# A graph layer's first residual sum kept in PSUM, h turned pair by pair, and two norms scaled on VectorE

## What was changed

`residual1` writes its sum back into the accumulator bank instead of an SBUF tile y1; `moments` and the first operation of `affine1` read it there, and that first operation also writes there. `feed` of a pair's first tile waits for h of that pair (`h_set`) instead of the sum (`y1_set`). `turn_h` of pair 0 stands after feed 1, that of pair 1 after feed 2. `affine1` of pair 0 moves into the loop over hidden tiles (k = 6), the root for it ahead of GpSimd's second `hidden_lo`, and `shifts` behind the statistics of pair 1. The scaling of norms 2 and 3 moves from ScalarE to VectorE as (y - mean) * root, and GpSimd's two offset operations per pair are dropped. `exps` does four Prelu and then four Exp, and `spread_sj` moves from k = 5 to k = 6.

```diff
+        def acc(t):
+            return ps_acc[t // 2][:, t % 2 * D:(t % 2 + 1) * D]
...
-            def offset_of(u_at, pair, mv, rstd, mr, nmr, signal):
...
-                tt(mr[:, s], mv[:, s, 0], rstd[:, s], ALU.mult).then_inc(signal, steps(1, 8))
-                pool.wait_ge(signal, u_at + steps(4 * pair + 3, 8))
-                tt(nmr[:, s], mr[:, s], neg_one[:, s], ALU.mult).then_inc(signal, steps(1, 8))
...
+                if v:
+                    rstd_of(v.at, 0, moments1, mv1, var1, rstd1, rstd1_set, 4)
                 if u:
                     hidden_lo(u, 1)
-                if v:
-                    rstd_of(v.at, 0, moments1, mv1, var1, rstd1, rstd1_set, 4)
...
-                    if prev and k in (3, 4):
-                        normalize2(prev, k - 3)
...
                 if half == 0 and next_unit:
-                    pe.wait_ge(y1_set, next_unit.at + steps(2 * pair + 2, NT))
+                    pe.wait_ge(h_set, next_unit.at + steps(2 * pair + 2, NT))
...
-                terms = [(g, w, k) for k in VEC_LO + list(POOL_LO)
+                terms = [(g, w, k) for k in VEC_LO[:-1] + list(POOL_LO) + VEC_LO[-1:]
...
-                    if w and k == 5:
+                    if w and k == 6:
                         spread_sj(w)
                 if u:
                     feed(u, 0, v)
                     feed(u, 1, v)
+                if v:
+                    turn_h(v, 0)
+                if u:
                     feed(u, 2, v)
                 if v:
-                    turn_h(v, 0)
                     turn_h(v, 1)
                 if u:
                     feed(u, 3, v)
...
-                    v_.scalar_tensor_tensor(out=y1[:, t, :], in0=ps_acc[pair][:, half * D:(half + 1) * D],
-                                            scalar=recip[:, t:t + 1], in1=x_res[:, t, :],
+                    v_.scalar_tensor_tensor(out=acc(t), in0=acc(t), scalar=recip[:, t:t + 1], in1=x_res[:, t, :],
                                             op0=ALU.mult, op1=ALU.add).then_inc(y1_set, steps(1, NT))
...
-                    v_.scalar_tensor_tensor(out=h[:, t, :], in0=y1[:, t, :], scalar=mv1[:, t, 0:1],
+                    v_.scalar_tensor_tensor(out=acc(t), in0=acc(t), scalar=mv1[:, t, 0:1],
                                             in1=g1_bc[:, u.layer, :], op0=ALU.subtract, op1=ALU.mult)\
...
-                    v_.scalar_tensor_tensor(out=h[:, t, :], in0=h[:, t, :], scalar=rstd1[:, t:t + 1],
+                    v_.scalar_tensor_tensor(out=h[:, t, :], in0=acc(t), scalar=rstd1[:, t:t + 1],
                                             in1=beta1_bc[:, u.layer, :], op0=ALU.mult, op1=ALU.add)\
...
+            def normalize2(u, pair):
+                dve.wait_ge(rstd2_set, u.at + steps(2 * pair + 2, 4))
...
+                    v_.tensor_scalar(x_new[:, t, :], y2[:, t, :], mv2[:, t, 0:1], rstd2[:, t:t + 1],
+                                     ALU.subtract, ALU.mult).then_inc(normed2, steps(1, NT))
...
+                    if u and old and last(old) and k in (2, 6):
+                        normalize3(old, k // 4)
+                    if prev and k in (2, 3):
+                        normalize2(prev, k - 2)
...
+                    if v and k == FT - 2:
+                        affine1(v, 0)
+                if v:
+                    residual1(v, 1)
+                    moments(v.at, 1, y1_set, acc, stats1, mv1, moments1)
                 if w:
                     shifts(w)
                 if v:
-                    residual1(v, 1)
-                    moments(v.at, 1, y1_set, y1, stats1, mv1, moments1)
-                if v:
-                    affine1(v, 0)
                     affine1(v, 1)
```

More of the change, by code:

```diff
@@ L103, in gnn_program @@
         neg_half = sb("neg_half", [P, NT])
-        neg_one = sb("neg_one", [P, NT])
         zero_col = sb("zero_col", [P, 1])
@@ L139, in gnn_program @@
         pt_lo = sb("pt_lo", [P, NT, N], F32R)
-        y1 = sb("y1", [P, NT, D])
         stats1 = sb("stats1", [P, NT, 6])
@@ L158, in gnn_program @@
         rstd2 = sb("rstd2", [P, NT])
-        mr2 = sb("mr2", [P, NT])
-        nmr2 = sb("nmr2", [P, NT])
         x_new = sb("x_new", [P, NT, D])
@@ L165, in gnn_program @@
         rstd3 = sb("rstd3", [P, NT])
-        mr3 = sb("mr3", [P, NT])
-        nmr3 = sb("nmr3", [P, NT])
         ps_hid = [psum(f"ps_hid{i}") for i in range(F1_BANKS)]
@@ L248, in x_first, with y2_row, x_first_row @@
             return both[:, u.parity]
+        def acc(t):
+            return ps_acc[t // 2][:, t % 2 * D:(t % 2 + 1) * D]
+        def y2_row(t):
+            return y2[:, t, :]
+        def x_first_row(u):
+            return lambda t: x_first(u)[:, t, :]
         def last(u):
@@ L436, in rstd_of @@
                 tt(rstd[:, s], var[:, s], neg_half[:, s], ALU.pow).then_inc(signal, steps(1, of))
-            def offset_of(u_at, pair, mv, rstd, mr, nmr, signal):
-                s = slice(2 * pair, 2 * pair + 2)
-                pool.wait_ge(signal, u_at + steps(4 * pair + 2, 8))
-                tt(mr[:, s], mv[:, s, 0], rstd[:, s], ALU.mult).then_inc(signal, steps(1, 8))
-                pool.wait_ge(signal, u_at + steps(4 * pair + 3, 8))
-                tt(nmr[:, s], mr[:, s], neg_one[:, s], ALU.mult).then_inc(signal, steps(1, 8))
             def scale2(u, pair):
-                rstd_of(u.at, pair, moments2, mv2, var2, rstd2, rstd2_set, 8)
-                offset_of(u.at, pair, mv2, rstd2, mr2, nmr2, rstd2_set)
+                rstd_of(u.at, pair, moments2, mv2, var2, rstd2, rstd2_set, 4)
             def scale3(u, pair):
-                rstd_of(at_last(u), pair, moments3, mv3, var3, rstd3, rstd3_set, 8)
-                offset_of(at_last(u), pair, mv3, rstd3, mr3, nmr3, rstd3_set)
+                rstd_of(at_last(u), pair, moments3, mv3, var3, rstd3, rstd3_set, 4)
             def add_b2(u):
@@ L494, in _ @@
             nc.gpsimd.memset(neg_half[:, :], -0.5).then_inc(consts_set, 1)
-            nc.gpsimd.memset(neg_one[:, :], -1.0).then_inc(consts_set, 1)
             nc.gpsimd.memset(zero_col[:, :], 0.0).then_inc(consts_set, 1)
@@ L502, in _ @@
             pool.wait_ge(ident_set, 4)
-            pool.wait_ge(consts_set, 4)
+            pool.wait_ge(consts_set, 3)
             def slot(old, prev, u, v, w):
@@ L578, in mask, with exps @@
                     .then_inc(masked, UNIT)
-            def exps(u, pair):
-                for t in (2 * pair, 2 * pair + 1):
+            def exps(u):
+                for t in range(NT):
                     act.wait_ge(scored, u.at + steps(t + 1, NT))
@@ L586, in exps @@
                                          alpha=SLOPE).then_inc(leaked, steps(1, NT))
[L587 to L592, removed]
+                act.wait_ge(shifted, u.at + UNIT)
+                if u.has_before():
+                    act.wait_ge(turned, u.at)
+                    act.wait_ge(recip_set, u.at)
+                for t in range(NT):
                     act.wait_ge(leaked, u.at + steps(t + 1, NT))
@@ L640, in hidden_hi @@
                     .then_inc(hid_hi_set, steps(1, FT))
[L642 to L656, removed]
             def load_gelu_table(u):
@@ L662, in load_gelu_table @@
                 nc.scalar.activation(gelu_probe[:, :], zero_col[:, :], ACT.Gelu).then_inc(gelu_ready, UNIT)
-            act.wait_ge(consts_set, 4)
+            act.wait_ge(consts_set, 3)
             def slot(old, prev, u, v, w):
-                if old and last(old) and not u:
-                    normalize3(old, 0)
-                    normalize3(old, 1)
                 if u and u.first_of_layer() and u.layer > 0:
@@ L684, in slot @@
                         mask(w)
-                    if prev and k in (3, 4):
-                        normalize2(prev, k - 3)
-                    if u and old and last(old) and k in (2, 6):
-                        normalize3(old, k // 4)
                 if u:
@@ L696, in slot @@
                     split_x(w)
-                    for pair in range(NP):
-                        exps(w, pair)
+                    exps(w)
                 if w and w.is_first():
@@ L899, in residual1, with moments @@
                     t = 2 * pair + half
-                    v_.scalar_tensor_tensor(out=y1[:, t, :], in0=ps_acc[pair][:, half * D:(half + 1) * D],
-                                            scalar=recip[:, t:t + 1], in1=x_res[:, t, :],
+                    v_.scalar_tensor_tensor(out=acc(t), in0=acc(t), scalar=recip[:, t:t + 1], in1=x_res[:, t, :],
                                             op0=ALU.mult, op1=ALU.add).then_inc(y1_set, steps(1, NT))
-            def moments(at, pair, ready, y, stats, mv, signal):
+            def moments(at, pair, ready, row, stats, mv, signal):
                 for half in range(2):
@@ L908, in moments @@
                     dve.wait_ge(ready, at + steps(t + 1, NT))
-                    v_.bn_stats(stats[:, t, :], y[:, t, :]).then_inc(signal, steps(1, 8))
```

(29 more changed lines are left out.)

## What the kernel has to compute

```python
for l in range(3):
    scores = leaky_relu(x @ wi + (x @ wj).T + b)          # 512 x 512
    attn = softmax(where(adj + eye > 0, scores, -inf))
    h = layernorm(x + attn @ x, g1[l], beta1[l])          # norm 1
    ff = gelu(h @ W1[l] + b1[l]) @ W2[l] + b2[l]          # 256 -> 1024 -> 256
    x = layernorm(h + ff, g2[l], beta2[l])                # norm 2
out = layernorm_plain(x_in + x)                           # norm 3
```

## Baseline

| what | value |
|---|---|
| time before, median of 3 runs | 1708.08 us (1707.8 to 1710.87) |
| the profiled execution | 1709.94 us, span 1708.2 us |
| TensorE matmul busy | 1560.8 us, 91% |
| VectorE busy | 1398.3 us, 82% |
| ScalarE busy | 1218.4 us, 71% |
| GpSimd busy | 1171.0 us, 69% |
| chain that ended last | VectorE 38%, TensorE 25%, issue 24%, GpSimd 6%, ScalarE 4% |

### Profiler output for the unedited kernel

The page is one execution under the profiler, slowest core; times in us unless marked ns, Lnnn a source line. Parts: engine busy times, 40 slices in busy tenths (PEclk is TensorE's granted clock), DMA queues, the critical chain, the costliest instruction groups (busy, mean ns, idle before and its releaser), DMA issues.

```text
span 1708.2 us, 34859 instructions
## 1 busy us (share of the span) xinstructions
PE 1560.8 (91%) x10560; PEld 1407.6 (82%) x10560; DVE 1398.3 (82%) x3536; ACT 1218.4 (71%) x2100; POOL 1171.0 (69%) x1570
## 2 busy tenths in 40 slices
PE   3789999999999899999999999989999999999994
PEld 2688888888888888988888898879888888888883
DVE  4778887888888788878888888888888888888862
ACT  4667777877777677767776776767777776777753
POOL 2556776777676666666665665676878778777777
PEclk9899999999999999999999999999999999999997
DMA  6422224223321321121112112212121221212201
GB/s 206 130 93 81 87 76 136 88 75 105 114 79 50 114 85 50 51 99 51 51 65 85 50 51 99 75 50 75 63 99 63 75 75 63 99 63 80 83 26 50
DMA packets 72924, 137.13 MB, mean 80 GB/s; under 512 B 7200, under 2 KB 44960, under 8 KB 72736
## 3 DMA queue, kind: packets, MB, share of 16 engines
q1 hardware_dynamic: 72736, 134.90, 23.1%
HBM read 101.33 MB, written 33.55 MB: 79 GB/s over the span
## 4 chain that ended last, share of the span: by engine, by line
DVE 38%; PE 25%; issue 24%; POOL 6%; ACT 4%; DVEq 1%; DMA 1%; POOLq 0%; ACTq 0%; SPq 0%
PE ps_acc L791 9%; PE ps_hid L726 8%; DVE score L867 6%; DVE hid_lo L945 5%; PE ps_turn L740 5%; DVE h L924 5%; DVE h L929 4%; DVE dot_junk L853 4%; DVE dot_junk L856 3%; POOL h_b L461 3%; DVE y L900 3%; ACT hid_hi L639 2%; DVE stats L909 2%; PE ps_turn L803 2%; DVE mv L913 2%
## 5 line engine op out<-in xcount | busy, mean ns | idle before, releaser
L791 PE MATMUL ps_acc<-w_hi,hid_hi 128*128 128x256 f32 x1536 | 444.2, 289 | 17.5 <-DVE hid_lo L945 17.3
L791 PE MATMUL ps_acc<-w_lo,hid_hi 128*128 128x256 f32 x1536 | 435.7, 284 | 0.0
L791 PE MATMUL ps_acc<-w_hi,hid_lo 128*128 128x256 f32 x1536 | 434.4, 283 | 0.0
L632 ACT ACTIVATE hid<-ps_hid,b_col 128x512 f32<-128x512 f32 x384 | 263.5, 686 | 196.5 <-PE ps_hid L726 196.5
L726 PE MATMUL ps_hid<-ht_hi,w_hi 128*128 128x512 f32 x768 | 316.5, 412 | 0.0
L791 PEld LDWEIGHTS ps_acc<-w_hi,hid_hi 128*128 128x128 f32 x1536 | 291.1, 190 | 23.1 <-DVE hid_lo L945 23.0
L726 PE MATMUL ps_hid<-ht_hi,w_lo 128*128 128x512 f32 x768 | 305.8, 398 | 0.0
L726 PE MATMUL ps_hid<-ht_lo,w_hi 128*128 128x512 f32 x768 | 304.7, 397 | 0.0
L791 PEld LDWEIGHTS ps_acc<-w_hi,hid_lo 128*128 128x128 f32 x1536 | 293.4, 191 | 0.0
L791 PEld LDWEIGHTS ps_acc<-w_lo,hid_hi 128*128 128x128 f32 x1536 | 292.7, 191 | 0.0
L434 POOL TENSOR_TENSOR var<-mv,eps_t 128x2 f32<-128x2 f32 x224 | 69.5, 310 | 321.8 <-DVE mv L913 321.7
(11 more groups left out here) (63 smaller groups left out, 3583.7 us busy)
## 6 DMA issues: line engine op xcount, KB each, us to landing
adj_t<-in_adj SPq DMA_DIRECT2D x16, 1024.0 KB, 6.6
x_mid<-x_new SPq DMA_DIRECT2D x32, 512.0 KB, 3.0
no_edge<-masks SPq DMA_DIRECT2D x32, 512.0 KB, 4.1
x_t<-x_mid SPq DMA_DIRECT2D x32, 512.0 KB, 3.9
x_res<-x_mid SPq DMA_DIRECT2D x32, 512.0 KB, 4.9
x_t<-in_x SPq DMA_DIRECT2D x16, 512.0 KB, 6.2
masks<-no_edge SPq DMA_DIRECT2D x16, 512.0 KB, 2.8
x_res<-in_x SPq DMA_DIRECT2D x16, 512.0 KB, 7.0
```

Source lines behind the costliest of these rows:

```text
L632: nc.scalar.activation(hid[:, k % G_RING, :], ps_hid[k % F1_BANKS][:, :], ACT.Gelu, bias=b1_col[:, u.layer, k:k + 1]).then_inc(hid_set, st ...
L791: mm = nc.tensor.matmul(ps_acc[pair][:, half * D:(half + 1) * D], g[:, k, cols], w[:, k, :], start=(n == 0), stop=(n == len(terms) - 1))
```

## Timing with the edit

The kernel now needs 15.1% more time.

| kernel | time, us | ratio to before, 95% interval |
|---|---|---|
| before | 1707.94 (1707.49 to 1710.87) | 1 |
| changed | 1966.59 (1964.69 to 1967.55) | 1.1509 (1.1489 to 1.1529) |

What follows compares the result with a forecast made beforehand. A VectorE-TensorE loop of 33.44 us per unit was taken as the bound; net about +2.4 us less some 0.4 gave +2.0 us per unit, over 47 units about +95 us: 1803 us, between 1740 and 1860.

Steps and rivals of the forecast that it cites:

- the wait of feed 0: At a unit's first feed: it likewise waits for affine1 of pair 0, behind hid_lo 6; no size of its own given.
- the wait of feed 2: Feed 2 can no longer run while h is made and waits for h of pair 1: one more feed, 2.96 us.
- the tail: From last h to next pt_lo, 5.22 us before: one more feed of 2.96 us, less some 0.4 for pair 0's turn.
- the prediction's own path: Unit loop, 33.44 us: VectorE from pt_lo to last h, then TensorE's turn of h, last feed and turn of probabilities.
- VectorE's stretch: VectorE from pt_lo to last h: shrinks about half a microsecond, affine1 2.0 us less, scalings about 1.5 us more.
- the scalings: Four scalings by mean and root that come to VectorE, on the loop: about 1.5 us added, by the statistics' 411 ns.
- The strongest way to the other side: PSUM operands free VectorE from waiting beside GpSimd in dots and hid_lo: over 3.5 us less per unit, about 1680 us; faster 0.10.

## Review

### Why the prediction was wrong in size

**The main cause of the 258.7 us.** TensorE's feeds, which ran beside VectorE's work, now stand behind it. A feed is TensorE's second product of the hidden layer for one of the four node tiles. Before, feed 0 started 18.5 us after the unit's first low part of the probabilities (pt_lo), and feeds 0 to 2 (8.6 us) were done by the time h was made. After, feed 0 starts at 23.30 us, when h of pair 0 is there. TensorE stands still for 5.03 us in such a unit (250.2 us in the whole trace), its clock falls, and four feeds with what follows come after that. Over the whole span TensorE is idle for 181.7 us more, and its matmuls, as many as before, are busy 75.9 us longer: together the 257.6 us by which the span grew.

The wait has two keys: h of pair 0, since the sum holds the accumulator bank that feed 0 writes, and the last low part of the hidden layer, which the new order puts behind h of pair 0. Giving back the bank alone left TensorE waiting 211.4 us for the low parts, and the kernel at 1954.9 us. So the price has to be read in steps: with the new order alone the kernel took 1837.1 us (+129), with the norms on VectorE added to it 1954.9 us (+118), with the hold added 1966.6 us (+12). Taken from the other side the steps agree: norms alone in the old order 1831.1 us (+123), and the norms taken out of the changed kernel gave 1853.8 us (-113). The hold's own 12 us does not make it innocent: in the same step the last h moved from 32.52 to 29.55 us, since making h from PSUM is shorter there, and in the old order, alone, the hold gave 2045.6 us in one run (+338), so the order is what the hold asks for.

Not every step acts through feed 0. With the norms alone, and with the new order alone where the clock held, the next pt_lo came 4.88 us behind the last h, as in most units before, and it was the last h that came later: at 30.65 and 30.37 us instead of 28.22. In the order of the change the norms act through feed 0 too: without them it starts after 21.15 us instead of 23.30.

**Direction: right.** Slower was forecast with 0.86, and the reason given, feeds that can no longer run while h is made, is what the trace shows.

**The step that failed: the wait of feed 0, put at nothing, and with it TensorE's clock.** The prediction priced the wait of feed 2 for h of pair 1, one more feed of 2.96 us in the tail between the last h and the next pt_lo. It dismissed the wait of feed 0 for pair 0 with a "likewise", without a sum, and no term stood for the clock. It is feed 0 that waits: h of pair 1 was ready at 941.38, and feed 2, kept by feeds 0 and 1, started at 943.86. The 5.03 us of standing still were followed by a granted clock of 0.50 over 5.70 us. Filling the wait with matmuls kept the clock at 1.00, and the unit took 37.42 us instead of 39.74, so the clock cost 2.3 us of it; in the next unit, of 38.71 us, it cost about 1.3. In all the filling gave back 57.5 us of the 258.7; in the third layer it was too short for the wait, so what the clock costs there is not shown.

At full clock the prediction's own path holds, and its tail was priced rightly: with the wait filled, the next pt_lo came 7.80 us behind the last h, and the forecast tail was 5.22 + 2.96 - 0.4 = 7.78 us. The two waits tie there, feed 2 starting less than 0.1 us after h of pair 1. So by itself the wait of feed 0 adds nothing to that path; what it adds is the clock.

**Mis-sized: VectorE's stretch.** It was to shrink by about half a microsecond; from pt_lo to the last h it grew from 28.22 to 29.55 us. The two terms in the sum were nearly right: affine1, the operations that make h, took 3.23 us (3.2 forecast, 5.18 before), the scalings 1.70 (about 1.5 forecast, though four times its 411 ns is 1.64). What lay outside them was GpSimd's timetable. Without the two offset operations a pair that the change drops, GpSimd begins its first low part and its additions of b2 earlier against VectorE (9.11 us after pt_lo instead of 9.70), and a second of the four tiles of dots falls beside them: 5.59 us for the dots against 4.58. In a steady unit all eight kernels agree: 4.6 us in the four with the offsets, 5.6 in the four without. The low parts on VectorE took 5.37 us for six against 4.66, that of hidden tile 6 alone 1.54 against 0.71, since GpSimd's second low part, moved behind the root for pair 0 of h, runs from 931.08 to 932.34. With the new order alone it took 1.57 us, so this comes from the order and not from the norms. Sum: -1.95 + 1.70 + 1.01 + 0.71 = +1.5 us, near the 1.33 measured; the rest are small terms of either sign, the largest a wait of 0.93 us for the root of pair 1. What affine1 gained went into operations that the diff does not touch. With the norms alone the same is seen: 2.57 us a unit against 1.70 us of scaling. The scalings of norm 3 were not counted at all: 64 of them, 35.6 us in the trace, most of them in the third layer, whose units take 41.7 us on average.

Put together, this unit grew by 6.30 us where 2.0 were forecast: about 2.6 are the tail, as forecast, 1.4 the stretch (half a microsecond the other way was forecast), and 2.3 the clock.

The strongest way to the other side, that PSUM operands would relieve VectorE's dots and low parts, went the opposite way: both took longer. Its price was off as well: a stretch 3.5 us shorter against a tail 2.56 us longer is 0.94 us a unit, about 1664 us and not 1680.

The Trainium skill's page "SBUF — State Buffer", section "Who interferes with whom", says that a VectorE instruction with two SBUF inputs contends with a GpSimd instruction that reads SBUF, and one with a single SBUF input outside the two-port modes does not. The trace agrees: two operations of affine1 with one input in PSUM took 0.79 us beside GpSimd's work on x_new (933.43 to 934.22), while the dots and low parts with two SBUF inputs took 0.94 to 1.54 us beside GpSimd instead of 0.42 to 0.69.

### What to carry to other kernels

Before a buffer is held longer, list who takes it next and what ran in the shadow of the old release; then sum the unit along every bank, not only along the one that is released last, and ask what TensorE's clock does behind each new wait. If one wait is taken away and the time stays, look for a second operand that is just as late: here h and the last low part, both behind the same stretch of VectorE. Removing instructions from an engine that holds little of the chain (GpSimd here, 6% before) can shift its remaining work onto operations of the critical engine.

### What the runs showed of the hardware that was not expected

Eighteen matmuls for each unit that compute nothing made a kernel 57.5 us faster: with TensorE idle for 5.03 us the next 26 matmuls ran at a granted clock of 0.50, 0.21 us apart; with the idle time filled down to 0.95 us they stayed at 1.00, 0.12 us apart. Moving one operand of a scalar_tensor_tensor to PSUM (and the result as well, for the first of the two) made it shorter on average, not longer: 483 and 471 ns against 796 and 718 ns in SBUF, and with the sum put back in SBUF in the new order, beside GpSimd's work, 985 and 798 ns. PSUM is not faster by itself: before, with GpSimd nearly idle, two such operations from SBUF took 0.88 us (at 822.42), as the two from PSUM did (0.87 us at 933.43); beside GpSimd's work on x_new the SBUF form took 1.82 us (at 825.78).
